# Routing in four interleaved chunks to fixed expert regions, with the loop head of TensorE at slot 100

**Trace summary.** The page is one execution under the profiler, slowest core; times in us unless marked ns, Lnnn a source line. Parts: engine busy times, 40 slices in busy tenths (PEclk is TensorE's granted clock), DMA queues, the critical chain, the costliest instruction groups (busy, mean ns, idle before and its releaser), DMA issues. The chain is left out here.

```text
span 8076.8 us, 143189 instructions
## 1 busy us (share of the span) xinstructions
PE 6817.6 (84%) x39539; PEld 4773.9 (59%) x39539; DVE 6885.2 (85%) x6710; ACT 6451.8 (80%) x10242; POOL 6100.4 (76%) x5283
## 2 busy tenths in 40 slices
PE   4978888888888888888888888888888888888887
PEld 3645655655665656556555655665565566556655
DVE  2249889988988898889889988988998898889888
ACT  1248888888888888888888888888888888888886
POOL 2137877887888788888877887887788778878875
PEclk9989999999999999999999999999999999999998
DMA  5111111111111111111111111111111111111112
GB/s 167 34 33 38 38 35 44 41 38 37 41 40 40 38 38 41 42 38 38 38 42 40 38 38 38 41 40 36 37 44 41 38 37 40 41 39 38 37 37 88
DMA packets 205422, 348.52 MB, mean 43 GB/s; under 512 B 24976, under 2 KB 63664, under 8 KB 204496
## 3 DMA queue, kind: packets, MB, share of 16 engines
q1 hardware_dynamic: 201216, 329.67, 15.2%
q0 software_dynamic: 3408, 9.33, 0.3%
HBM read 318.04 MB, written 20.88 MB: 42 GB/s over the span
## 5 line engine op out<-in xcount | busy, mean ns | idle before, releaser
L743 POOL TENSOR_TENSOR drive<-du,brep 128x512 f32<-128x512 f32 x4096 | 5610.7, 1396 | 856.1 <-DVE du L978 641.1
L784 ACT ACTIVATE ps_d<-delta,cur 128x512 f32<-128x512 f32 x4096 | 2827.0, 690 | 867.1 <-DVE state L930 846.3
L1085 PE MATMUL ps_r<-ident,state 128*128 128x128 f32 x16384 | 2575.0, 281 | 565.1 <-ACT prod L791 338.6
L791 ACT ACTIVATE prod<-ps_r,bcT 128x512 f32<-128x512 f32 x4096 | 2784.7, 680 | 262.5 <-PE ps_r L1085 250.8
L930 DVE TENSOR_TENSOR_SCAN state<-ps_d,carry,drive 128x512 f32<-128x512 f32 x2048 | 2518.9, 1265 | 274.9 <-ACT ps_d L784 138.1
L930 DVE TENSOR_TENSOR_SCAN state<-ps_d,drive 128x512 f32<-128x512 f32 x2048 | 2394.1, 1205 | 280.2 <-ACT ps_d L784 139.4
L1092 PE MATMUL ps_y<-ident,prod 128*128 128x128 f32 x16384 | 2508.6, 278 | 27.6 <-ACT prod L791 25.4
L1085 PEld LDWEIGHTS ps_r<-ident,state 128*128 128x128 f32 x16384 | 1867.4, 143 | 878.3 <-ACT prod L791 558.0
L1092 PEld LDWEIGHTS ps_y<-ident,prod 128*128 128x128 f32 x16384 | 1960.3, 143 | 694.5 <-issue 489.1
L1125 PE MATMUL ps_r<-xm,w_inx_sb 128*128 128x512 f32 x1024 | 534.3, 648 | 189.6 <-ACT prod L791 181.9
L969 DVE SCALAR_TENSOR_TENSOR xc<-xpad,taps,xc 128x512 f32<-128x512 f32 x768 | 657.4, 856 | 2.9
(11 more groups left out here) (136 smaller groups left out, 4471.4 us busy)
## 6 DMA issues: line engine op xcount, KB each, us to landing
brep<-bc_dram SPq DMA_DIRECT2D x1024, 256.0 KB, 3.3
w_sb<-w SPq DMA_DIRECT2D x8, 1024.0 KB, 17.9
w_all<-w SPq DMA_DIRECT2D x8, 1024.0 KB, 13.0
xs_dram<-nothing SPq DMA_DIRECT2D x1, 5011.5 KB, 35.0
xb<-xs_dram SPq DMA_DIRECT2D x39, 128.5 KB, 2.0
w_all<-x SPq DMA_DIRECT2D x1, 4096.0 KB, 14.7
w_inx_sb<-w_in SPq DMA_DIRECT2D x8, 512.0 KB, 4.0
w_inz_sb<-w_in SPq DMA_DIRECT2D x8, 512.0 KB, 4.0
```

The lines of the kernel that those rows point to most:

```text
L743: nc.gpsimd.tensor_tensor(drive[:, k % DRIVE, :], du[:, j, :], brep[:, n % BREP, :], ALU.mult).then_inc(drive_set, 1)
L784: nc.scalar.activation(ps_d[:, k % 2, :], delta[h][:, j, :], ACT.Exp, scale=cur[h][:, a:a + 1]).then_inc(decay_set, 1)
L791: nc.scalar.activation(prod[:, t, :], ps_r[:, item_place(U, h, kind, item), :], ACT.Copy, scale=bcT[(h + 1) % 2 if item[1] == "prev" else ...
L1085: last = nc.tensor.transpose(out[:, j * P:(j + 1) * P], state[n % 2][:, j, t * P:(t + 1) * P], ident[:])
```

**Starting point.**

| what | value |
|---|---|
| median of 3 runs | 8077.58 us |
| profiled execution, its own time | 8078.57 us |
| its span in the trace | 8076.8 us |
| TensorE busy | 6817.6 us (84%) |
| VectorE busy | 6885.2 us (85%) |
| ScalarE busy | 6451.8 us (80%) |
| GpSimd busy | 6100.4 us (76%) |
| clearing of `xs_dram` | 1 transfer of 5011.5 KB, 35.0 us from issue to landing |
| busy TensorE, 0 to 40 us / 40 to 90 us / 90 to 134 us | 1.28 / 38.91 / 0.00 us |
| busy VectorE, the same stretches | 23.65 / 10.40 / 0.00 us |

**Computes.**

```python
xn = _layernorm(x, axis=-1)
s = _L0_attn_ref(xn, ...)                 # 8 layers: x = x + _mamba_layer(x, ...)
g = _silu(_L0_ffn_ref(xn, Wr, W1, b1, W2, b2))
x = x + s * g

# inside _L0_ffn_ref, x is (4096, 256)
router_probs = softmax(x @ Wr)            # 8 experts
expert_idx = argmax(router_probs)
p_max = max(router_probs)
out = p_max * (onehot(expert_idx) . (gelu(x @ w1 + b1, approximate=False) @ w2 + b2))
```

**Patch.** The rows of `x` come in four transfers of eight tiles, and measuring, normalising, turning and routing go by chunks, in an order written out for each engine. Each expert has a fixed region of `CAP` rows in `xs_dram`, so a token's row is the region's start plus the expert's count so far; GpSimd scatters a chunk once its slots are set. The clearing of the whole of `xs_dram` goes; in its place stand eight scatters of 128 empty rows, one behind the last row of each expert, and one transfer for the blocks that no expert uses. Where a block lies is now computed (`fetch`), and SyncE reads it into a register for each load. The loop of TensorE in `mamba` gets `head_slot` 100, so that its body begins at slot 100 of an instruction block.

```diff
@@ -45,7 +45,11 @@
 NTILE = TOK // P
 
 BLOCKS = (TOK + EXPERTS * (P - 1)) // P
-CONSTS = 3 + EXPERTS + NTILE + BLOCKS
+CONSTS = 5 + 2 * EXPERTS + NTILE + BLOCKS
+CH = 8
+CHUNKS = NTILE // CH
+CAP = TOK + P
+IDLE = BLOCKS - NTILE
 EPS = 1e-5
 NOBODY = 1 << 20
...
@@ -104,9 +108,10 @@
+        fetch = sb("fetch", [P, BLOCKS], I32)
-        x_in, id_set, early_in, late_in = sem("x_in"), sem("id_set"), sem("early_in"), sem("late_in")
+        x_in, id_set, early_in, late_in = [sem(f"x{c}_in") for c in range(CHUNKS)], sem("id_set"), sem("early_in"), sem("late_in")
...
             @block.sync
             def _(sp):
-                sp.dma_start(xt[:, :, 0:D], x.rearrange("(i p) d -> p i d", p=P)).then_inc(x_in, 16)
+                for c in range(CHUNKS):
+                    sp.dma_start(xt[:, c * CH:(c + 1) * CH, 0:D],
+                                 x[c * CH * P:(c + 1) * CH * P, :].rearrange("(i p) d -> p i d", p=P)).then_inc(x_in[c], 16)
+                    if c == 0:
+                        sp.dma_start(wr_sb[:], wr).then_inc(wr_in, 16)
+                sp.dma_start(b1_sb[:], b1).then_inc(small_in, 16)
                 sp.wait_ge(nothing_set, 2)
-                sp.dma_start(xs_dram.rearrange("(b p) d -> p b d", p=P),
-                             nothing[:].unsqueeze(1).to_broadcast([P, BLOCKS, D + 1])).then_inc(cleared, 16)
-                sp.dma_start(wr_sb[:], wr).then_inc(small_in, 16)
-                sp.dma_start(b1_sb[:], b1).then_inc(small_in, 16)
+                sp.dma_start(xs_dram[EXPERTS * CAP:, :].rearrange("(b p) d -> p b d", p=P),
+                             nothing[:].unsqueeze(1).to_broadcast([P, IDLE, D + 1])).then_inc(cleared, 16)
                 sp.dma_start(b2_sb[:], b2.to_broadcast([P, EXPERTS * D])).then_inc(small_in, 16)
                 for e in range(EXPERTS):
                     sp.dma_start(w1_sb[:, e], w1[:, :, e * FF:(e + 1) * FF]).then_inc(early_in, 16)
@@ -178,15 +192,24 @@
                                         base=0, pattern=[[1, P]], channel_multiplier=-1).then_inc(const_set, 1)
                 for e in range(EXPERTS):
                     nc.gpsimd.memset(order[:, :, e:e + 1], float(EXPERTS - e)).then_inc(const_set, 1)
+                nc.gpsimd.memset(follows[:, :, 1:CH], 1.0).then_inc(const_set, 1)
+                nc.gpsimd.memset(follows[:, :, 0:1], 0.0).then_inc(const_set, 1)
+                for e in range(EXPERTS):
+                    nc.gpsimd.memset(base[:, 0, e:e + 1], float(e * CAP)).then_inc(const_set, 1)
                 for i in range(NTILE):
                     nc.gpsimd.memset(step[:, :, i:i + 1], float(i * P)).then_inc(const_set, 1)
                 for b in range(BLOCKS):
                     nc.gpsimd.memset(block_no[:, b, :], float(b)).then_inc(const_set, 1)
-                pool.wait_ge(slot_set, 1)
-                pool.wait_ge(cleared, 16)
                 for i in range(NTILE):
+                    if i % CH == 0:
+                        pool.wait_ge(slot_set, i // CH + 1)
                     nc.gpsimd.indirect_dma_start(out=xs_dram, out_offset=bass.IndirectOffsetOnAxis(slot[:, i:i + 1], 0),
                                                  in_=xt[:, i, :], in_offset=None).then_inc(moved, 16)
+                pool.wait_ge(tail_set, 1)
+                pool.wait_ge(nothing_set, 2)
+                for e in range(EXPERTS):
+                    nc.gpsimd.indirect_dma_start(out=xs_dram, out_offset=bass.IndirectOffsetOnAxis(tail[:, e:e + 1], 0),
+                                                 in_=nothing[:], in_offset=None).then_inc(moved, 16)
 
             @block.vector
             def _(dve):
@@ -198,116 +221,198 @@
...
+                nc.vector.tensor_scalar(above[:], below[:], -1.0, float(P - 1), ALU.mult, ALU.add).then_inc(number_set, 1)
+                dve.wait_ge(number_set, 5)
+                def measure(c):
+                    dve.wait_ge(x_in[c], 16)
+                    for i in range(c * CH, (c + 1) * CH):
+                        nc.vector.bn_stats(stats[:, i, :], xt[:, i, 0:D]).then_inc(stats_done, 1)
+                    for i in range(c * CH, (c + 1) * CH):
+                        dve.wait_ge(stats_done, i + 1)
+                        nc.vector.bn_aggr(mv[:, i, :], stats[:, i, :]).then_inc(mv_done, 1)
+                def normalise(c):
+                    part = slice(c * CH, (c + 1) * CH)
+                    dve.wait_ge(std_done, c + 1)
+                    nc.vector.reciprocal(rstd[:, part], std[:, part]).then_inc(rstd_done, 1)
+                    dve.wait_ge(rstd_done, c + 1)
+                    for i in range(c * CH, (c + 1) * CH):
+                        nc.vector.tensor_scalar(xt[:, i, 0:D], xt[:, i, 0:D], mv[:, i, 0:1], rstd[:, i:i + 1],
+                                                ALU.subtract, ALU.mult).then_inc(xn_done, 1)
+                def route(c):
+                    part = slice(c * CH, (c + 1) * CH)
+                    logits = ps_r[:, c % 2, 0:CH * EXPERTS].rearrange("p (i e) -> p i e", e=EXPERTS)
+                    per_token = lambda a: a.unsqueeze(2).to_broadcast([P, CH, EXPERTS])
+                    at = 8 * c
+                    dve.wait_ge(routed, c + 1)
+                    if c:
+                        dve.wait_ge(slot_set, c)
+                        dve.wait_ge(based, c)
+                    nc.vector.tensor_reduce(best[:], logits, AX_X, ALU.max).then_inc(rs, 1)
+                    dve.wait_ge(rs, at + 1)
+                    nc.vector.tensor_tensor(prob[:], logits, per_token(best[:]), ALU.subtract).then_inc(rs, 1)
+                    dve.wait_ge(rexp, c + 1)
+                    nc.vector.tensor_reduce(total[:], prob[:], AX_X, ALU.add).then_inc(rs, 1)
...
+                    nc.vector.tensor_tensor(chosen[:].rearrange("p e i -> p i e"), mark[:], per_token(best[:]),
+                                            ALU.is_equal).then_inc(chosen_set, 1)
+                    here = ps_n[:, 0:EXPERTS * CH].rearrange("p (e i) -> p e i", e=EXPERTS)
+                    ranks = ps_w[:, 0:EXPERTS * CH].rearrange("p (e i) -> p e i", e=EXPERTS)
+                    per_expert = lambda a: a.unsqueeze(2).to_broadcast([P, EXPERTS, CH])
+                    dve.wait_ge(ranked, 2 * c + 2)
+                    nc.vector.tensor_tensor_scan(upto[:].rearrange("p e i -> p (e i)"), follows[:].rearrange("p e i -> p (e i)"),
+                                                 ps_n[:, 0:EXPERTS * CH], 0.0, ALU.mult, ALU.add).then_inc(ds, 1)
+                    dve.wait_ge(ds, 5 * c + 1)
+                    nc.vector.tensor_tensor(place[:], upto[:], here, ALU.subtract).then_inc(ds, 1)
+                    nc.vector.tensor_tensor(base[:, c + 1, :], base[:, c, :], upto[:, :, CH - 1], ALU.add).then_inc(based, 1)
...
+                    nc.vector.tensor_copy(slot[:, part], total[:]).then_inc(slot_set, 1)
+                    nc.vector.sem_inc(rs, 2)
+                measure(0)
+                measure(1)
+                normalise(0)
+                measure(2)
+                normalise(1)
+                route(0)
+                measure(3)
+                normalise(2)
+                route(1)
+                normalise(3)
+                route(2)
+                route(3)
+                d = 5 * CHUNKS
+                filled = base[:, CHUNKS, :]
+                dve.wait_ge(based, CHUNKS)
+                nc.vector.tensor_scalar(tail[:], filled, above[:, 0:1], None, ALU.add).then_inc(tail_set, 1)
+                nc.vector.tensor_tensor(counts[:], filled, base[:, 0, :], ALU.subtract).then_inc(ds, 1)
+                dve.wait_ge(ds, d + 1)
+                nc.vector.tensor_tensor(over[:], step[:], counts[:].unsqueeze(2).to_broadcast([P, EXPERTS, NTILE]), ALU.is_lt).then_inc(ds, 1)
+                dve.wait_ge(ds, d + 2)
...
+                dve.wait_ge(ds, d + 3)
...
+                dve.wait_ge(ds, d + 4)
...
+                dve.wait_ge(ds, d + 5)
...
+                dve.wait_ge(ds, d + 6)
+                nc.vector.tensor_tensor(past[:], past[:], blocks[:].unsqueeze(1).to_broadcast([P, BLOCKS, EXPERTS]), ALU.mult).then_inc(ds, 1)
...
+                dve.wait_ge(ds, d + 8)
+                nc.vector.tensor_reduce(within[:], past[:], AX_X, ALU.add).then_inc(ds, 1)
+                dve.wait_ge(ds, d + 9)
+                nc.vector.tensor_tensor(within[:], block_no[:, :, 0], within[:], ALU.subtract).then_inc(ds, 1)
+                dve.wait_ge(ds, d + 10)
+                nc.vector.tensor_scalar(within[:], within[:], float(P), above[:, 0:1], ALU.mult, ALU.add).then_inc(ds, 1)
+                dve.wait_ge(ds, d + 11)
+                nc.vector.scalar_tensor_tensor(fetch[:], of_block[:], float(CAP), within[:], ALU.mult, ALU.add).then_inc(ds, 1)
...
             @block.scalar
...
+                def deviate(c):
+                    part = slice(c * CH, (c + 1) * CH)
+                    act.wait_ge(mv_done, (c + 1) * CH)
```

(178 more changed lines are left out.)

**Outcome.** The edit hardly moved the run time (-0.31%).

The changed kernel takes 8049.69 us (median of 20 runs, 8031.49 to 8081.4) where the kernel before takes 8078.27 us (20 runs, 8065.12 to 8093.89). The ratio is 0.9969 with a 95% interval of 0.9959 to 0.9978: about 25 us (18 to 33) less; the two medians themselves lie 28.6 us apart. The two profiled executions lie further apart, 8035.4 against 8076.8 us of span.

The account below looks back on a forecast made before the run. The prediction took the opening to be bound by a chain, not an engine at peak. Scatters ending 21 us sooner, less 2 us for register reads, gave about 19 us: 8077.6 - 19 = 8059 us, range 8026 to 8077.

Parts of the forecast that it names:

- What bounds the opening: Opening, before the first expert block at 135.71 us: bound by a chain, not by an engine at peak.
- GpSimd will wait between chunks: GpSimd's scatters: 40 would take 51 us without waits, but program order on VectorE and ScalarE makes it wait after its first slot.
- The third chunk's slots near 79 us: Routing: third slots set near 79 us, then 24 scatters of 1.26 us to 109 against 130.4, so 21 us less.
- the 19 us that were forecast: Opening's net gain reaching the end: 21 us from earlier scatters less an estimated 2 us for register reads.
- The clearing out of the scatters' way: Opening: the change takes the five-megabyte clearing out of the scatters' way; eight tail scatters add 10 us.
- About 2 us given back by the register reads: Ahead of the first block loads: register reads give back an estimated 2 us of the gain.
- The loop head can return little, so nothing is added: TensorE's loop, about 0.12 us wait at the change of turn: a better head returns at most 4 us; nothing added.
- The strongest way to the other side: Head at slot 100: TensorE waits 1.1 us for instructions at each of 30 turns; 33 us come back, time 8091 us.

**Why the prediction was right, and which steps were not.**

The forecast was 8059 us (8026 to 8077), faster; measured were 8049.69 us, 25 us less than before by the ratio of 0.9969 (0.9959 to 0.9978). The main cause of the measured gain is that GpSimd's scatters now overlap with normalising and routing: the first expert block starts at 109.66 us instead of 135.71, 26.05 us sooner. With all scatters held until the last chunk is routed, and the rest of the new opening left in, it started at 135.69 us and the kernel took what it took before (ratio 0.9998). The second half of the change, the head slot (the loop of TensorE pinned to begin at slot 100 of an instruction block), gains nothing in the old program (ratio 1.0001 when put in alone); without it the new one is 1.2% slower than before instead of 0.3% faster. The gain of the opening was forecast for the right reason. That nothing had to be added for the loop was luck.

- **What bounds the opening: right.** It was called a chain (normalise, turn, route, scatter, load) and not an engine at peak. After the change TensorE still stands idle 34.16 us ahead of the first block, waiting for the load of it; the chain got shorter. Its last stretch, from 71.66 to 101.79 us, runs at GpSimd's own pace of 1.27 us a scatter.
- **GpSimd will wait between chunks: right, and two of its causes were named.** It waited 7.49 and 3.50 us for the second and third slots. As forecast, VectorE measured the last chunk only behind the route of the first (from 40.43 us), and the exponentials stood behind ScalarE's copies of a later chunk (6.05 us of waiting for the second chunk's). Not named was TensorE's order: the ranking of the first chunk stood behind all products of the second (7.80 us), which held up the first scatter too.
- **The third chunk's slots near 79 us: mis-sized.** They were set at 71.38 us, 7.6 us sooner. The estimate used the step lengths of before, and a routing step on a quarter of the tokens took 0.22 us instead of 0.42; with 18 such steps a chunk that is an estimated 3.6 us for each of three chunks, part of it behind waits, so it is large enough. How the 79 was added up is not known, so which step was too long stays open. From there the sum ran as forecast: 24 scatters back to back, the last ending at 101.79 us and not at 109. This one term is the difference between the 19 us that were forecast and the 26 us found.
- **The clearing out of the scatters' way: the wrong thing in its way.** In the kernel before the clearing, issued at 1.31 us, had landed by about 45 us, and the first scatter went out at 90.02. What it held up were the small loads issued behind it, and with them TensorE's start: issued behind these loads, it let TensorE start at 30.93 instead of 38.72 us and the first block at 128.21 us, 7.5 us sooner without any chunks.
- **About 2 us given back by the register reads: the sum near, the cause half of it.** SyncE issued the first block load 5.7 us after the end of the last scatter, before 3.2: 2.5 us. Only about 1.0 us of it is the register read with its arithmetic; the other 1.4 us, for which nothing was put down, passed before SyncE's wait for the scatters ended (4.5 us after the last of them, before 3.1). Why that signal came later no run shows.
- **The loop head can return little, so nothing is added: the number held, the step failed.** It took the head as it lay in the kernel before (0.12 us at the change of turn) for the state without the slot. But a different opening moves all code behind it, the loop too. With the new opening and no head slot the kernel took 8164.88 us against 8067.15 (ratio 1.012): 3.3 us of waiting for instructions at each of 29 returns to the head, and 4.10 us a turn more than with the slot, 119 us in all, with the half clock behind the pause. The slot takes that away. In the old opening it changed nothing (8067.07 against 8067.15 us).
- **The strongest way to the other side: the right mechanism at the wrong place.** It feared 1.1 us of instruction wait a turn at slot 100. The wait exists, is three times as long, and sits at the head that no slot pins: 33 fulfilled waits, put into the old opening to move the loop as far, cost 1.48% (8185.94 against 8067.09 us). Slot 100 was a lucky choice: with slot 0 in its place the changed kernel took 8144.61 us, 1.05% more than before.

What stays open: why some places of the loop are bad. Slot 100 and the old place waited 0.17 and 0.12 us a turn, slot 0 and the place behind the new opening some 3 us. The count of instruction packets doesn't tell them apart: slot 0 has 364 and waits, slot 100 has 365 and doesn't. The moment of a packet does: every branch at the end of a turn that lasts 3 us or more has one start inside it, and the shorter ones have none. Why it starts so late at these places no run shows, and no other slot was tried. The profiled executions of before and after also differ by 15 us beyond the opening; most of that is the spread of single executions, as the profiled one of the changed kernel is 12.5 us below its median.

**What to carry to other kernels.**

Whoever lengthens or shortens the code ahead of a long loop should look at the first instructions of a turn in the trace, for an idle time that ends in "issue" (the engine waited for nothing that the profile shows), before the change is judged: here a gain of 25 us would have read as a loss of 98 us. Pin the head, and try more than one slot. And where a serial step of many small transfers closes a stage, feed it as soon as its first inputs exist. What sets the end is the last feeding for which it had to wait, and the transfers behind that one: here the third of four, at 71.66 us, with 24 transfers to go. It is worth counting back from there.

**What the runs showed of the hardware that was not expected.**

A loop of TensorE with the same instructions took 233.74 or 237.84 us a turn by where it lies in the program. In the slow place each return to the head waited 3.3 us on the mean. In the turn shown the granted clock behind the pause was 0.50 (1.2 GHz) for 2.6 us, where 1.00 (2.4 GHz) was granted ahead of it; a turn took 4.10 us longer, the pauses only 3.1 us. The Trainium skill, "Runtime: NRT & Kernel Launch", section "Instruction fetch mechanics", says that a taken branch whose target is not in the two blocks at hand makes the engine wait for a fetch. The waits at the slow places agree with that: 3.40 us in the turn shown, with one instruction packet that starts 0.4 us into them. At slot 100 the same branch was followed by 0.17 us and no packet started inside it, so the branch does not always pay. The same section gives 16 KiB as the size of an instruction block: 5.98 MB over 365 packets in the changed kernel are 16.4 KB each, which agrees.
